# Soft mixture of a one-core four-layer kernel: unrolled schedule, statistics once, combine weights scaled in two halves

## The chip, the cores and the metric

One core of a Trainium2 chip runs the whole program. The time is the device time of one execution in microseconds (us), and the median of several runs is compared. Five engines work side by side and meet only through semaphores: TensorE (PE in the rows, its weight loads PEld), VectorE (DVE), ScalarE (ACT), GpSimd (POOL) and SyncE (SP), which here issues the DMAs.

## The reference, cut to what matters

Four layers of gated cross attention and a gated feed-forward part; x is (8, 512, 256). The change is in the feed-forward part of the second layer, a soft mixture of 64 experts (n) with 32 slots (p) each, 2048 slots in all:

```python
def _L1_ffn_ref(x, phi_w, phi_b, expert_w, expert_b):
    ...
    logits = (jnp.einsum('tzd,ed->tze', x, phi_w) + phi_b).reshape(t, z, n, p)
    D = jax.nn.softmax(logits, axis=3)
    C = jax.nn.softmax(logits, axis=2)
    X_tilde = jnp.einsum('tznp,tzd->npd', D, x)
    X_tilde = jnp.clip(X_tilde, -33000.0, 65000.0)
    mu = jnp.mean(X_tilde, axis=-1, keepdims=True)
    var = jnp.mean(jnp.square(X_tilde - mu), axis=-1, keepdims=True)
    X_tilde = (X_tilde - mu) * jax.lax.rsqrt(var + LN_EPS)
    X_tilde = jnp.tanh(X_tilde)
    Y_tilde = jnp.einsum('npd,ndH->npH', X_tilde, expert_w) + expert_b[:, None, :]
    Y = jnp.einsum('tznp,npH->tzH', C, Y_tilde)
    return Y
...
x = x + jnp.tanh(g_ffn[1]) * _L1_ffn_ref(_layernorm(x, axis=-1), L1_ffn_phi_w, L1_ffn_phi_b, L1_ffn_expert_w, L1_ffn_expert_b)
```

## The kernel before, in words

x stays in SBUF for the whole program (g.X, 128 partitions, 32 row tiles of 256 columns, four tiles t to each of the eight batches b). A stage runs as a block in which every engine has its own stream; at its end all engines meet. The soft mixture is `soft_moe_stage`, with three such blocks, which the prediction calls dispatch (tiles named l1a_), experts (l1b_) and combine (l1c_). Tiles named l1f_ are kept across them: phi split in a high and a low part (phi_h, phi_l), the bias in bfloat16 in three rows (biasb), the expert inputs and outputs XS.

The logits of a row tile are made in fp32r as three products per feature chunk (high by high, high by low, low by high: `split_products`, L1379) and one bfloat16 product for the bias (L1868); for that the normalised rows are turned by TensorE (L2050, L2340) and VectorE splits the turned chunk in XH (a cast, L1872) and XL (a subtraction, L1873).

**Dispatch** passes twice over all batches, each time for half of the slots, since the sums (acc, four banks of PSUM) hold 1024 slots. A unit of work is a tile of 128 tokens by 512 slots, eight to a batch. For each: logits by TensorE into one of four banks; VectorE takes the maximum of each expert's 32 slots (L1951) and subtracts it (L1953); ScalarE exponentiates (L2013); VectorE sums (L1961) and inverts (L1962); GpSimd multiplies (L2031); TensorE adds the products with the normalised rows to acc (L2095). Logits run three tiles ahead (LEAD) of the accumulation. The order on each engine is a loop over pairs of batches with register arithmetic for the semaphores' values. Between tiles VectorE does the next batch's layer norm in six pieces (`layer_norm_pieces`: moments L86 and L90, 19 small steps of an inverse root L57 to L65, normalising L99), two pieces behind each tile, and raises s_xn behind the third pair (L1999); TensorE waits for that before it turns the rows (L2050). The layer norm of a batch is computed here twice and in combine once more; each half begins with one that nothing covers, and computes three tiles more than there are (134 in all, of 128).

The stage opens with phi and the bias loaded on SP's queue; VectorE rounds the one bias row to bfloat16 three times, each time on what was left (L1931 to L1933), then makes phi_l (L1937), then does the first layer norm.

**Experts** turns 512 slots at a time, four turns. SP's queue carries four loads of expert weights (1 MB each), 16 of bias rows, and in each further turn the same again.

**Combine** takes one row tile of 128 tokens by all 2048 slots at a time, 32 of them. TensorE makes four banks of logits; VectorE reduces each over the experts (L2244), reduces the four results (L2246), subtracts (L2249); ScalarE exponentiates in two halves (L2310); VectorE sums 2048 columns by slot number (L2257) and inverts (L2258); GpSimd multiplies all 2048 columns (L2294) into CW, of which there is one; TensorE turns CW in sixteen transposes (L2359) through two banks, which ScalarE copies to CT in four copies (L2315); TensorE multiplies by XS (L2367); VectorE adds the gated result to x (L2282). In TensorE's order, logits of tile n + 1 stand ahead of the transposes and products of tile n. The turn of the next batch's rows (L2340) stands between the logits and the products of the batch's last tile but one; it waits for s_xn (L2278), and the next batch's first logits wait until VectorE has written the single XH and XL (L1874). The loop computes weights for a 33rd tile.

Two small classes, which exist before the change and are used by other stages, matter for the new code. `Ring` (L162) takes a list of named fills and hands out banks in turn: wait_room waits until the fill one ring earlier is emptied, wait_filled and wait_emptied for a fill itself, all against constants. `Patient` (L185) leaves out a wait for a value that the engine has already seen.

Of the kernel before, what the change touches and what calls it, by code (L numbers as in the profile page):

```python
# [12 lines left out]
ALU = mybir.AluOpType  # L13
# [6 lines left out]
P = 128  # L20
# [1813 lines left out]
def soft_moe_stage(nc, g, dr):  # L1834
# [14 lines left out]
    with ExitStack() as outer:  # L1849
# [20 lines left out]
        def columns(dve, ch, xh, xl, bank, done):  # L1870

            ch.link(nc.vector.tensor_copy(xh, bank))  # L1872
            ch.link(nc.vector.tensor_tensor(xl, bank, xh.bitcast(F32), ALU.subtract))  # L1873
            dve.sem_inc(done, 1)  # L1874


        with ExitStack() as ctx:
# [18 lines left out]
            BEFORE, PER_BATCH = DC + LEAD, DC + TILES
            HALF_FILLS = BEFORE + B * PER_BATCH
            dbanks = [ctx.enter_context(nc.psum_tensor(f"l1a_d{i}", [P, 512], F32)) for i in range(4)]
            acc = ctx.enter_context(nc.psum_tensor("l1a_acc", [P, 4, 512], F32))
            s_df, s_de = sem("d_filled"), sem("d_emptied")  # L1900
            s_w, s_v, s_xn = sem("weights"), sem("chain"), sem("xn")
            s_bias, s_phi = sem("bias"), sem("phi_hi")
            s_sub, s_exp, s_sum, s_dw, s_use = sem("shifted"), sem("exp"), sem("sums"), sem("weights_d"), sem("used")
            s_acc, s_out = sem("acc_full"), sem("acc_out")
            ngroup = QW // NP
            XT_AT = LEAD + 1
# [643 lines left out]
```

## Time and profile before

| | |
|---|---|
| median of 3 runs | 6021.31 us (6020.09 to 6023.70) |
| the profiled execution, its own time | 6013.37 us |
| its span | 6011.6 us |
| busy, share of the span | PE 87%, PEld 51%, DVE 67%, ACT 34%, POOL 23% |
| granted clock of TensorE, mean | 0.944 of full speed |
| instructions | 76283 |

Times in the rows are counted from the start of the span. A row of the order of time gives start, duration, engine, line and operation, what is written from what, and behind it in brackets how long the engine had been idle and what ended that. The median of a run without a profile stands 8 us above the profiled execution's own time.

### The profile page before, as it was taken

What the parts mean: (1) busy time and instruction counts of PE and PEld (TensorE: products, weight loads), DVE (VectorE), ACT (ScalarE), POOL (GpSimd) and SP (SyncE); (2) the same over time, 40 slices, a digit from 0 to 9 for tenths busy, and PEclk for the clock granted to TensorE, in tenths of its full rate; (3) what the DMA queues carried; (4) which work ended last, traced back from release to release, by engine and by line L of the source; (5) the groups of instructions that cost most, each with busy time, mean ns of one, the idle gap of its engine ahead of it and who ended that gap; (6) DMA issues with size and microseconds to landing.
All of it is one profiled execution on the core that took longest, in us unless ns stands there. A gap on an engine that the chain in (4) does not pass through costs nothing. (4 is left out here: it accounts for less than half of the span.)

```text
span 6011.6 us, 76283 instructions
## 1 busy us (share of the span) xinstructions
PE 5234.0 (87%) x26566; PEld 3079.6 (51%) x26696; DVE 4019.5 (67%) x8857; ACT 2018.3 (34%) x2528; POOL 1362.7 (23%) x765
## 2 busy tenths in 40 slices
PE   5999999987999878785888869999699989997887
PEld 2444444433444456563766633333488863433776
DVE  6666666545777677776777765555577676666777
ACT  1333333332433311110222225445444426665222
POOL 2555555520444312220222211111000011110000
PEclk9999999998999989897999979999899989998998
DMA  1000000000000000004000000000100000000000
GB/s 57 8 4 4 4 4 1 1 5 22 8 8 8 15 1 1 1 1 126 0 0 0 0 32 8 4 8 1 48 0 0 0 16 11 8 4 27 0 0 28
DMA packets 74480, 70.97 MB, mean 12 GB/s; under 512 B 12146, under 2 KB 69555, under 8 KB 73971
## 3 DMA queue, kind: packets, MB, share of 16 engines
q1 hardware_dynamic: 74228, 67.78, 3.6%
q8 instruction: 138, 2.26, 0.2%
q14 instruction: 114, 0.93, 0.1%
HBM read 63.57 MB, written 4.19 MB: 11 GB/s over the span
## 5 line engine op out<-in xcount | busy, mean ns | idle before, releaser
L397 POOL TENSOR_TENSOR l0x_SU<-l0x_SU,l0x_PT 128x1024 f32<-128x1024 f32 x192 | 458.6, 2389 | 186.5 <-ACT l0x_PT L531 170.2
L641 DVE TENSOR_REDUCE l0x_mpart<-l0x_d 128x1 f32<-128x512 f32 x512 | 328.7, 684 | 250.4 <-PE l0x_d L445 240.0
L1116 DVE CUSTOM_DVE_ANT_0 l2x_masked_scores<-l2x_d,l2x_mbn 128x512 bf16<-128x512 f32 x512 | 329.0, 688 | 145.3 <-PE l2x_d L934 143.6
L531 ACT ACTIVATE l0x_PT<-l0x_a 128x1024 f32<-128x1024 f32 x256 | 262.1, 1024 | 481.7 <-PE l0x_a L466 481.7
L1018 ACT ACTIVATE l2x_PT<-l2x_a 128x1024 f32<-128x1024 f32 x256 | 262.4, 1025 | 349.0 <-PE l2x_a L950 348.5
L1119 DVE TENSOR_REDUCE l3x_negm<-l3x_d 128x1 bf16<-128x512 f32 x512 | 325.3, 686 | 73.4 <-PE l3x_d L934 67.3
L1018 ACT ACTIVATE l3x_PT<-l3x_a 128x1024 f32<-128x1024 f32 x256 | 261.6, 1025 | 207.5 <-PE l3x_a L950 206.2
L2367 PE MATMUL l1c_d<-l1f_XS,l1c_CT 128*128 128x256 f32 x1024 | 257.3, 402 | 58.5 <-DVEq L1874 39.4
L477 PE MATMUL l0x_o<-l0x_PT,l0x_V 128*64 128x512 f32 x1024 | 286.1, 639 | 0.0
L2294 POOL TENSOR_TENSOR l1c_CW<-l1c_LC,l1c_r 128x2048 f32<-128x2048 f32 x33 | 152.0, 4607 | 560.5 <-DVE l1c_r L2258 560.5
L2095 PE MATMUL l1a_acc<-l1a_XN,l1a_DW 128*128 128x256 f32 x1024 | 251.4, 390 | 22.9 <-POOL l1a_DW L2031 19.4
L2013 ACT ACTIVATE l1a_LC<-l1a_LC 128x512 f32<-128x512 f32 x134 | 84.6, 632 | 553.9 <-DVEq L1956 553.9
L2031 POOL TENSOR_TENSOR l1a_DW<-l1a_LC,l1a_r 128x512 f32<-128x512 f32 x134 | 140.9, 1052 | 532.7 <-DVE l1a_r L1962 528.1
L2367 PEld LDWEIGHTS l1c_d<-l1f_XS,l1c_CT 128*128 128x128 f32 x1024 | 197.9, 201 | 93.3 <-issue 41.6
L638 DVE TENSOR_REDUCE l1x_negm<-l1x_d 128x1 bf16<-128x512 f32 x256 | 164.3, 686 | 104.9 <-PE l1x_d L445 95.1
L2095 PEld LDWEIGHTS l1a_acc<-l1a_XN,l1a_DW 128*128 128x128 f32 x1024 | 199.4, 196 | 50.2 <-POOL l1a_DW L2031 25.7
L1379 PE MATMUL l2f_d<-l2f_w2h,l2f_HH 128*128 128x256 f32 x768 | 217.1, 283 | 6.5 <-DVEq L1474 5.3
L1379 PE MATMUL l2f_d<-l2f_w2h,l2f_HL 128*128 128x256 f32 x768 | 215.6, 281 | 0.0
L1379 PE MATMUL l2f_d<-l2f_w2l,l2f_HH 128*128 128x256 f32 x768 | 215.5, 281 | 0.0
L2315 ACT COPY l1c_CT<-l1c_a 128x512 f32<-128x512 f32 x128 | 71.9, 586 | 405.9 <-PE l1c_a L2359 404.2
L531 ACT ACTIVATE l1x_PT<-l1x_a 128x1024 f32<-128x1024 f32 x128 | 131.1, 1024 | 196.4 <-PE l1x_a L466 196.2
L1545 ACT ACTIVATE l2f_HF<-l2f_a,l2f_b 128x512 f32<-128x512 f32 x192 | 132.3, 689 | 188.1 <-PE l2f_a L1379 183.9
(540 smaller groups left out, 13409.5 us busy)
## 6 DMA issues: line engine op xcount, KB each, us to landing
l1b_EW<-in_L_expert_w SPq DMA_DIRECT2D x16, 1024.0 KB, 8.4
X<-in_x SPq DMA_DIRECT2D x1, 4096.0 KB, 14.1
l0x_CN<-in_ctx SPq DMA_DIRECT2D x8, 512.0 KB, 3.8
l1x_CN<-in_ctx SPq DMA_DIRECT2D x8, 512.0 KB, 3.9
l2x_CN<-in_ctx SPq DMA_DIRECT2D x8, 512.0 KB
l3x_CN<-in_ctx SPq DMA_DIRECT2D x8, 512.0 KB
out<-X SPq DMA_DIRECT2D x1, 4096.0 KB, 13.5
l2f_HF<-in_L_W SPq DMA_DIRECT2D x6, 512.0 KB, 4.9
```

Source lines behind the costliest of these rows:

```text
L397: nc.gpsimd.tensor_tensor(total, so_far, PT[:, u % NPT, :, :], ALU.add).then_inc(s_su, 1)
L477: last = mm(bank_o[HALF * e:HALF * (e + 1), :], V[:, b % VB, kc, h * HALF:(h + 1) * HALF], PT[:, u % NPT, e, :], start=kc == 0, stop=kc == ...
L531: nc.scalar.activation(PT[:, u % NPT, :, :], bank[:, :, :], ACT.Exp).then_inc(A.emptied, 1)
L638: nc.vector.tensor_reduce(negm[:, p % 2, qc, HALF * e:HALF * e + 1], bank, AX.X, ALU.max, negate=True).then_inc(Dv.emptied, 1)
L641: nc.vector.tensor_reduce(mpart[:, p % 2, qc, e, kh:kh + 1], bank, AX.X, ALU.max).then_inc(Dv.emptied, 1)
L1018: nc.scalar.activation(PT[:, n % NPT, :, :], bank[:, :, :], ACT.Exp).then_inc(A.emptied, 1)
L1116: nc.vector.tensor_tensor_reduce(masked_scores[:, Dv.at[step] % 3, :], bank, mbn[:, qc, :], -1.0, 3e38, ALU.add, ALU.min, least).then_inc( ...
L1119: nc.vector.tensor_reduce(least, bank, AX.X, ALU.max, negate=True).then_inc(Dv.emptied, 1)
L1379: last = pe.matmul(out, a, b, start=k == 0, stop=stop and k == len(products) - 1, skip_group_check=stop)
L2095: last = pe.matmul(acc[:, i // 2, (i % 2) * D:(i % 2) * D + D], DW[:, (u * TILES + k) % RING, j * P:(j + 1) * P], XN2[:, u, t, :], start=F ...
L2294: nc.gpsimd.tensor_tensor(CW[:, :].rearrange("p (n q) -> p n q", q=NP), LC[:, t % 2, :].rearrange("p (n q) -> p n q", q=NP), r[:, :].unsqu ...
L2367: last = pe.matmul(out[:, 0:D], CT[:, t % 2, s, :], XS[:, s, :], start=s == 0, stop=s == SC - 1)
```

## The change

Only `soft_moe_stage` changes.

- The blocks of dispatch and combine are written out without loops: each engine goes through one list of steps p, and all waits are against constants (Ring, Patient).
- The mean and inverse root of all 32 row tiles are computed once, at the opening of dispatch (first batch 0, then the other seven together), and kept (mv, y). A batch is afterwards only normalised: in dispatch ahead of its turn by three steps, with three buffers XN3; in combine once per batch.
- XH and XL have two buffers for all stages; ScalarE writes XH, VectorE only XL.
- In dispatch the logits run six tiles ahead of the accumulation; VectorE's maximum, subtraction, sum and reciprocal in one step are those of tiles p, p - 1, p - 2 and p - 3. ScalarE empties acc. There are 128 tiles, both halves in one stream.
- The bias is loaded into three rows and split by GpSimd, beside VectorE's statistics. Phi is loaded in two DMAs.
- The first four loads of expert weights are issued at the end of dispatch's queue, not at the start of experts.
- In combine the transposes and products of tile p - 2 follow the logits of tile p. LC has three buffers, CW two. The scaling of a tile's weights is split: VectorE multiplies the lower 1024 columns, GpSimd the upper 1024; TensorE waits for each half by itself.

The core of the diff:

```diff
-XN = keep("XN", [P, T, D])
-XH, XL = keep("XH", [P, DC, S], F32R), keep("XL", [P, DC, S], F32R)
-st = statistics(nc, g, outer, "l1f_")
+XH, XL = keep("XH", [P, 2, DC, S], F32R), keep("XL", [P, 2, DC, S], F32R)
+mv, y = keep("mv", [P, B * T, 2]), keep("y", [P, B * T])
+EW = keep("EW", [P, T, EC * DC, HO])
+s_ew = [g.semaphore(f"l1f_experts{t}") for t in range(T)]
...
+    for c in range(DC):
+        sp.dma_start(phi[:, c, :], dr["L1_phiT"].rearrange("(c p) n -> c p n", p=P)[c]).then_inc(s_w[c], 16)
+    sp.wait_ge(s_brow, 1)
+    for row in (0, 32, 64):
+        sp.dma_start(brow[row:row + 1, :], dr["L1_phi_b"].rearrange("(o n) -> o n", o=1)).then_inc(s_brow, 16)
+    for t in range(T):
+        sp.dma_start(EW[:, t, :, :], ew_rows[:, t * EC * DC:(t + 1) * EC * DC, :]).then_inc(s_ew[t], 16)
...
+    def statistics_of(b0, b1):
+        n0, n1 = b0 * T, b1 * T
+        for n in range(n0, n1):
+            ch.step(nc.vector.bn_stats(six[:, n, :], g.X[:, n * D:(n + 1) * D]))
+        ch.settle()
+        for n in range(n0, n1):
+            ch.step(nc.vector.bn_aggr(mv[:, n, :], six[:, n, :]))
+        ch.settle()
+        for make in rsqrt_steps(nc, mv[:, n0:n1, 1], y[:, n0:n1], t_[:, n0:n1]):
+            ch.link(make())
...
+    def normalised(w):
+        if w >= 3:
+            dve.wait_ge(s_use, PER * (w - 2))
+        for t in range(T):
+            n = w % B * T + t
+            ch.step(nc.vector.tensor_scalar(XN3[:, w % 3, t, :], g.X[:, n * D:(n + 1) * D], mv[:, n, 0:1],
+                                            y[:, n:n + 1], ALU.subtract, ALU.mult))
+        ch.settle()
+        dve.eng.sem_inc(s_xn, 1)
+    statistics_of(0, 1)
+    normalised(0)
+    statistics_of(1, B)
     for c in range(DC):
         dve.wait_ge(s_phi, c + 1)
+        ch.link(nc.vector.tensor_tensor(phi_l[:, c, :], phi[:, c, :], phi_h[:, c, :].bitcast(F32),
+                                        ALU.subtract))
+    dve.eng.sem_inc(s_phl, 1)
+    for p in range(-4, N + 3):
+        if (p + 7) % PER == 0 and 0 < (p + 7) // PER < 2 * B:
+            normalised((p + 7) // PER)
+        if 0 <= p < N:
+            Dv.wait_filled(dve, ("lg", p))
+            ch.step(nc.vector.tensor_reduce(m[:, p % RING, :], in_slots(Dv.bank(("lg", p))[:, :]), AX.X, ALU.max))
+            after["max", p] = ch.n
+        n = p - 1
+        if 0 <= n < N:
+            dve.wait_ge(s_v, after["max", n])
+            if n >= RING:
+                dve.wait_ge(s_dw, n - RING + 1)
+            nc.vector.tensor_tensor(in_slots(LC[:, n % RING, :]), in_slots(Dv.bank(("lg", n))[:, :]),
+                                    m[:, n % RING, :].unsqueeze(2).to_broadcast([P, ngroup, NP]),
+                                    ALU.subtract).then_inc(Dv.emptied, 1)
+        w = turn_at(p)
+        if w is not None:
+            for c in range(DC):
+                dve.wait_ge(s_xh, w * DC + c + 1)
+                nc.vector.tensor_tensor(XL[:, w % 2, c, :], Dv.bank(("xT", w, c))[:, :],
+                                        XH[:, w % 2, c, :].bitcast(F32), ALU.subtract).then_inc(Dv.emptied, 1)
+        n = p - 2
+        if 0 <= n < N:
+            dve.wait_ge(s_exp, n + 1)
+            ch.step(nc.vector.tensor_reduce(r[:, n % RING, :], in_slots(LC[:, n % RING, :]), AX.X, ALU.add))
+            after["sum", n] = ch.n
+        n = p - 3
+        if 0 <= n < N:
+            dve.wait_ge(s_v, after["sum", n])
+            nc.vector.reciprocal(r[:, n % RING, :], r[:, n % RING, :]).then_inc(s_sum, 1)
...
+    for parts in (((0, 65),), ((32, 64), (64, 65)), ((64, 65),)):
+        for p0, p1 in parts:
+            nc.gpsimd.tensor_copy(biasb[p0:p1, :], brow[p0:p1, :]).then_inc(s_pch, 1)
+        links += len(parts)
+        pool.wait_ge(s_pch, links)
+        if parts[0][0] < 64:
+            for p0, p1 in parts:
+                nc.gpsimd.tensor_tensor(brow[p0:p1, :], brow[p0:p1, :], biasb[p0:p1, :],
+                                        ALU.subtract).then_inc(s_pch, 1)
+            links += len(parts)
+            pool.wait_ge(s_pch, links)
+    pool.eng.sem_inc(s_bias, 1)
...
+    for p in range(-4, N + LEAD):
+        w = turn_at(p)
+        if w is not None:
+            pe.wait_ge(s_xn, w + 1)
+            for c in range(DC):
+                step = ("xT", w, c)
+                Dv.wait_room(pe, step)
+                for t in range(T):
+                    last = nc.tensor.transpose(Dv.bank(step)[:, t * P:(t + 1) * P],
+                                               XN3[:, w % 3, t, c * P:(c + 1) * P], g.ident[:, :])
+                last.then_inc(Dv.filled, 1)
+        if 0 <= p < N:
+            step = ("lg", p)
+            w, k = p // PER, p % PER
+            pe.wait_ge(s_phl, 1)
+            pe.wait_ge(s_bias, 1)
+            Dv.wait_emptied(pe, ("xT", w, DC - 1))
+            Dv.wait_room(pe, step)
+            logits_of(nc.tensor, Dv.bank(step)[:, :], XH[:, w % 2, :, :], XL[:, w % 2, :, :], k // 2,
+                      w // B * 2 + k % 2).then_inc(Dv.filled, 1)
+        n = p - LEAD
+        if n >= 0:
+            w, k = n // PER, n % PER
+            half, q = w // B, k % 2
+            if n % (N // 2) < 2:
+                for i in (2 * q, 2 * q + 1):
+                    if half:
+                        pe.wait_ge(s_out, i + 1)
+                    nc.tensor.matmul(acc[:, i, :], zeros[:, 0:P], zeros[:, :], start=True, stop=False,
+                                     skip_group_check=True)
+            pe.wait_ge(s_dw, n + 1)
...
+        n = p - 1
+        if 0 <= n < N:
+            dve.wait_ge(s_exp, 2 * n + 2)
+            if n >= 2:
+                dve.wait_ge(s_cw, n - 1)
+            ch.link(nc.vector.tensor_reduce(r[:, n % 2, :], by_slot(LC[:, n % 3, :]), AX.X, ALU.add))
+            ch.link(nc.vector.reciprocal(r[:, n % 2, :], r[:, n % 2, :]))
+            dve.eng.sem_inc(s_rec, 1)
+            if n >= 2:
+                A.wait_filled(dve, ("cT", n - 2, QB4 - 1))
+            nc.vector.tensor_tensor(CW[:, n % 2, 0:SL // 2].rearrange("p (n q) -> p n q", q=NP),
+                                    LC[:, n % 3, 0:SL // 2].rearrange("p (n q) -> p n q", q=NP),
+                                    r[:, n % 2, :].unsqueeze(1).to_broadcast([P, NE // 2, NP]),
+                                    ALU.mult).then_inc(s_cw1, 1)
+        if 0 <= p < N:
+            for q in range(QB4):
+                dve.wait_ge(s_lg, p * QB4 + (q + 1))
+                ch.step(nc.vector.tensor_reduce(m4[:, p % 2, :, q], by_slot(lg[q][:, :]), AX.X, ALU.max))
+            ch.settle()
+            ch.link(nc.vector.tensor_reduce(m[:, p % 2, :], m4[:, p % 2, :, :], AX.X, ALU.max))
+            if p >= 3:
+                dve.wait_ge(s_cw, p - 2)
+                dve.wait_ge(s_cw1, p - 2)
+            for q in range(QB4):
+                nc.vector.tensor_tensor(LC[:, p % 3, q * QW:(q + 1) * QW].rearrange("p (n q) -> p n q", q=NP),
+                                        lg[q][:, :].rearrange("p (n q) -> p n q", q=NP),
+                                        m[:, p % 2, :].unsqueeze(1).to_broadcast([P, QW // NP, NP]),
+                                        ALU.subtract).then_inc(s_sub, 1)
...
+        n = p - BEHIND
+        if n >= 0:
+            Dv.wait_filled(dve, ("out", n))
...
+    pool = Patient(pool)
+    for n in range(N):
         pool.wait_ge(s_rec, n + 1)
+        if n >= 2:
+            A.wait_filled(pool, ("cT", n - 2, QB4 - 1))
+        nc.gpsimd.tensor_tensor(CW[:, n % 2, SL // 2:SL].rearrange("p (n q) -> p n q", q=NP),
+                                LC[:, n % 3, SL // 2:SL].rearrange("p (n q) -> p n q", q=NP),
+                                r[:, n % 2, :].unsqueeze(1).to_broadcast([P, NE // 2, NP]),
+                                ALU.mult).then_inc(s_cw, 1)
...
+        for q in range(QB4):
+            turned(p - BEHIND, q)
+            if q % 2:
+                exps(p, q // 2)
...
+        n = p - BEHIND
+        if n >= 0:
+            for q in range(QB4 + 1):
+                if q < QB4:
+                    pe.wait_ge(s_cw1 if q < QB4 // 2 else s_cw, n + 1)
+                    step = ("cT", n, q)
+                    A.wait_room(pe, step)
```

## Rows read from the trace of the kernel before

**Rows 1.** Windows (span, then busy us and count by engine, PEclk, DMA share, GB/s).

```profile
2088.70:2743.00 654.30, 503.17 (x2081) 392.35 (x2116) 512.41 (x1188) 88.32 (x136) 140.85 (x134) 0.89 0.01 4
2743.00:2820.00 77.00, 30.29 (x288) 18.79 (x288) 40.99 (x164) 4.22 (x4) 0.00 (x0) 0.63 0.79 246
2820.00:3455.00 635.00, 540.34 (x2507) 425.59 (x2532) 462.17 (x710) 136.88 (x194) 152.03 (x33) 0.94 0.00 0
```

**Rows 2.** TensorE's waits in dispatch, then combine (us in total, times, longest).

```profile
PE l1a_d L2050 <- DVEq L1999: 73.1, 16, 5.1
...
PE l1c_d L2367 <- DVEq L1874: 39.4, 8, 5.2
PE l1c_d L2340 <- DVEq L2278: 14.9, 8, 2.1
```

**Rows 3.** TensorE in order of time, dispatch (start, us).

```profile
2301.74 1.95 PE L2050 MATMUL l1a_d<-ident,l1a_XN 128*128 128x128 f32 x8 [3.62 <-DVEq L1999]
...
2316.03 1.89 PE L2095 MATMUL l1a_acc<-l1a_XN,l1a_DW 128*128 128x256 f32 x8
...
2319.38 1.89 PE L2095 MATMUL l1a_acc<-l1a_XN,l1a_DW 128*128 128x256 f32 x8
...
2336.57 1.97 PE L2050 MATMUL l1a_d<-ident,l1a_XN 128*128 128x128 f32 x8 [4.85 <-DVEq L1999]
```

**Rows 4.** VectorE in order of time, dispatch.

```profile
2316.23 0.69 DVE L1951 TENSOR_REDUCE l1a_m<-l1a_d 128x16 f32<-128x512 f32 x1 [0.64 <-PE l1a_d L1868]
...
2318.70 0.25 DVE L1962 RECIPROCAL l1a_r<-l1a_r 128x16 f32<-128x16 f32 x1
...
2334.23 2.15 DVE L99 TENSOR_SCALAR l1a_XN<-X,l1f_mv,l1f_y 128x256 f32 x4
```

**Rows 5.** TensorE in order of time, combine.

```profile
3223.70 0.59 PE L1379 MATMUL l1c_lg<-l1f_phi_h,l1f_XH 128*128 128x512 f32 x1
...
3239.38 0.58 PE L1379 MATMUL l1c_lg<-l1f_phi_h,l1f_XH 128*128 128x512 f32 x1
...
3253.60 3.72 PE L2367 MATMUL l1c_d<-l1f_XS,l1c_CT 128*128 128x256 f32 x16 [1.70 <-ACT l1c_CT L2315]
...
3256.97 0.59 PE L1379 MATMUL l1c_lg<-l1f_phi_h,l1f_XH 128*128 128x512 f32 x1
```

**Rows 6.** VectorE in order of time, combine.

```profile
3224.21 0.48 DVE L2282 SCALAR_TENSOR_TENSOR X<-l1c_d,tg,X 128x256 f32 x1
...
3235.80 3.72 DVE L2257 TENSOR_REDUCE l1c_r<-l1c_LC 128x32 f32<-128x2048 f32 x1 [1.67 <-ACT l1c_LC L2310]
...
3239.56 0.35 DVE L2258 RECIPROCAL l1c_r<-l1c_r 128x32 f32<-128x32 f32 x1
...
3247.86 2.48 DVE L2244 TENSOR_REDUCE l1c_m<-l1c_lg 128x32 f32<-128x512 f32 x4
```

**Rows 7.** GpSimd and VectorE side by side, two attention stages.

```profile
178.12 5.14 POOL L397 TENSOR_TENSOR l0x_SU<-l0x_SU,l0x_PT 128x1024 f32<-128x1024 f32 x2
...
178.25 2.78 DVE L659 TENSOR_TENSOR l0x_AT<-l0x_OS,l0x_RB 128x512 f32<-128x512 f32 x1
...
3559.67 1.28 POOL L846 TENSOR_TENSOR l2x_F<-l2x_F 128x512 f32<-128x512 f32 x1 [30.22 <-DVEq L1109]
3559.71 0.69 DVE L1116 CUSTOM_DVE_ANT_0 l2x_masked_scores<-l2x_d,l2x_mbn 128x512 bf16<-128x512 f32 x1 [0.18 <-PE l2x_d L934]
```

**Rows 8.** GpSimd's groups by form (count, then busy us, mean ns, idle before).

```profile
L2294 POOL TENSOR_TENSOR l1c_CW<-l1c_LC,l1c_r 128x2048 f32<-128x2048 f32 x33 | 152.0, 4607 | 560.5 <-DVE l1c_r L2258 560.5
...
L853 POOL CAST l2x_HI<-l2x_F 128x512 fp32r<-128x512 f32 x32 | 19.6, 611 | 102.2 <-PE l2x_a L918 101.0
```

**Rows 9.** Opening of dispatch in order of time.

```profile
2109.68 4.62 DVE L1937 TENSOR_TENSOR l1f_phi_l<-l1a_phi,l1f_phi_h 128x2048 fp32r<-128x2048 f32 x2
...
2128.21 0.80 PE L1379 MATMUL l1a_d<-l1f_phi_h,l1f_XH 128*128 128x512 f32 x1 [2.27 <-DVEq L1874]
```

**Rows 10.** First turn of the experts in order of time.

```profile
2762.30 1.42 DVE L2163 TENSOR_TENSOR l1f_XS<-l1b_d,l1b_EB 128x256 f32 x4 [6.71 <-DMA l1b_EB<-in_L_expert_b]
```

More of the change, by code:

```diff
@@ L1903, in soft_moe_stage @@
[L1903 to L1906, printed above, removed]
+            m, r = sb("m", [P, RING, QW // NP]), sb("r", [P, RING, QW // NP])
+            six, t_ = sb("six", [P, B * T, 6]), sb("t", [P, B * T])
+            PER = T * 2
+            N = 2 * B * PER
+            ngroup = QW // NP
+            fills = []
+            for n in range(-4, N):
+                if (n + 4) % PER == 0 and n + 4 < N:
+                    fills += [("xT", (n + 4) // PER, c) for c in range(DC)]
+                if n >= 0:
+                    fills.append(("lg", n))
@@ new lines, in soft_moe_stage @@
+            Dv = Ring(g, [ctx.enter_context(nc.psum_tensor(f"l1a_d{i}", [P, 512], F32)) for i in range(4)], "l1a_d", fills)
+            acc = ctx.enter_context(nc.psum_tensor("l1a_acc", [P, 4, 512], F32))
+            s_w, s_v, s_xn, s_xh = [sem(f"weights{c}") for c in range(DC)], sem("chain"), sem("xn"), sem("x_hi")
+            s_bias, s_phi, s_phl, s_brow = sem("bias"), sem("phi_hi"), sem("phi_lo"), sem("bias_rows")
+            s_exp, s_sum, s_dw, s_use = sem("exp"), sem("sums"), sem("weights_d"), sem("used")
@@ L2117, in soft_moe_stage @@
             dbanks = Banks(g, [ctx.enter_context(nc.psum_tensor(f"l1b_d{i}", [P, 512], F32)) for i in range(4)], "l1b_d", DC + T)
-            s_ew, s_eb, s_v, s_xn = [sem(f"experts{t}") for t in range(T)], sem("bias"), sem("chain"), sem("slots")
+            s_eb, s_v, s_xn = sem("bias"), sem("chain"), sem("slots")
             s_th = sem("tanh")
@@ new lines, in _, with normalised @@
+                ch = Chain(dve, s_v)
+                dve = Patient(dve)
+                ch.eng = dve
+                def normalised(b):
+                    if b:
+                        Dv.wait_filled(dve, ("xT", b - 1, DC - 1))
+                    for t in range(T):
+                        n = b * T + t
+                        ch.step(nc.vector.tensor_scalar(XN[:, t, :], g.X[:, n * D:(n + 1) * D], mv[:, n, 0:1],
+                                                        y[:, n:n + 1], ALU.subtract, ALU.mult))
+                    ch.settle()
+                    dve.eng.sem_inc(s_xn, 1)
@@ L2312, in turned @@
[L2312 to L2328 removed]
+                    act.wait_ge(s_sub, n * QB4 + (half + 1) * QB4 // 2)
@@ L2371, in _ @@
[L2371 to L2384 removed]
+                pe = Patient(pe)
```

457 lines of the change are left out of this document (143 added, 314 removed).

## Prediction

> **What bounds the kernel now.** I cut the span into the three parts of the soft mixture: dispatch (l1a) 654.3 us, experts (l1b) 77.0, combine (l1c) 635.0 [rows 1]. Nothing outside them is touched, so the sum is made there alone. In dispatch and combine TensorE has the largest share of busy time but is granted only 0.89 and 0.94 of its clock, so something makes it pause. The waits name it [rows 2]: in dispatch 73.1 us over 16 waits for VectorE's semaphore at L1999 (the next batch's normalised rows), in combine 39.4 us over 8 for the transposed rows (L1874) and 14.9 over 8 for the normalised ones (L2278). TensorE's own order of time shows what lies between the waits: in dispatch one tile costs 3.35 us (accumulations at 2316.03 and 2319.38) while VectorE still waits 0.64 us per tile, so a tile away from the turn is already TensorE-bound; a batch takes 34.8 us between two turns, with 4.85 us idle before the second [rows 3, 4]. In combine a tile costs 15.68 us when nothing is late (3223.70 to 3239.38) and 17.59 when the third copy of the combine weights is late (3239.38 to 3256.97, with the 1.70 us wait) [rows 5].
>
> **Dispatch.** Removed: per batch and half the statistics and the 19-step inverse root, and one of two VectorE passes per transposed chunk (ScalarE writes XH). VectorE keeps per tile three passes of 0.69 us (one shown) and a reciprocal of 0.25 [rows 4], about 2.7 us with gaps, per batch four normalisings (2.15 us at most, since that row includes a stall) and two subtractions: 8 x 2.7 + 2.2 + 1.4 = 25 us against TensorE's 8 x 3.35 + 1.2 = 28.0 (a turn's eight transposes show 1.97 us after the pause [rows 3], half of that at the full clock; I take 1.2 between). Rows are normalised three tiles before the turn, and logits run six tiles ahead of the accumulation with four banks, so no wait of TensorE's is near. It becomes the bound: 16 x 28.0 = 448 us. The six logits tiles that were computed for nothing at the ends of the halves go with the openings. Four more for filling the pipeline at a slow clock, two for the middle, where ScalarE empties four banks between accumulations that logits cover, four for the last copies: 458. ScalarE gains 16 x 2 copies and 8 of acc, VectorE loses them; ScalarE has 88 us of work in 654 [rows 1].
>
> The opening is not shortened. Before, first logits come at 2128.21 [rows 9], 39.5 us after the stage starts. Afterwards VectorE does the statistics while phi loads, but the bias is split on GpSimd: four casts and three subtractions of 2048 columns. The rows have a cast of 512 columns at 0.611 us, so 2.4 each, and a 2048-column product at 4.6 [rows 8]: 9.8 + 13.8 = 23.5 us from the landing of the bias rows at about 2098. That is 2122. But GpSimd then holds VectorE up. At 178.25 a VectorE product of 512 columns with both inputs in SBUF took 2.78 us where passes of 512 columns take 0.69 [rows 4], while GpSimd's of 178.12 ran [rows 7]. While GpSimd's chain lasts, each small step of the inverse root waits out one instruction; three or four steps get through, the others (3 us) and phi_l's low parts (4.62 us [rows 9]) follow: first logits at about 2130, 41 us after the start. Bounds: 2118 if GpSimd's chain cost nothing, 2137 if all seven took 4.6 and the same tail followed. The stage takes 41 + 458 = 499: **155 us less**. Its queue on SP gets three rows of bias and the first four expert loads, hidden: dispatch moves 4 GB/s [rows 1].
>
> **Experts.** The four loads no longer stand ahead of the 16 bias loads, which come 6 us earlier; VectorE waited 6.71 us for them in the first turn [rows 10], but TensorE's last product lands only 2 us before that turn's end. **2 us less.**
>
> **Combine.** Unrolled, one tile deeper. In a step TensorE does logits p, then transposes and products of tile p-2, and VectorE begins its next step when that output is full. Relative to TensorE's next logits VectorE's output add starts at 0.51 us (3224.21 after 3223.70), the sum over slots at 0.9, lasts 3.72, reciprocal to 5.0 [rows 5, 6]. Now VectorE and GpSimd are released together for their halves. VectorE's half, 1024 columns, is by phi_l's row (2 x 2048 columns in 4.62) 1.16 us [rows 9]; GpSimd's is half of 4.61, 2.3 us [rows 8].
>
> Here the change meets its own collision. Both read LC and r in SBUF. In an unrolled stage with the same form (a semaphore from VectorE, then GpSimd's instruction and VectorE's own next one) GpSimd starts at 3559.67 and VectorE at 3559.71 [rows 7]: GpSimd is first. So I expect VectorE's half to wait out GpSimd's 2.3 us and end at 8.6 instead of 6.4. The Trainium skill, "SBUF — State Buffer", section "SBUF: two separate sides", says that the pair of ports that VectorE and GpSimd share is an exclusive lock for a whole instruction, taken by whichever starts first, and that a VectorE op with two SBUF inputs takes it; the trace agrees (2.78 us for 0.69). By that rule the halves run one after the other; if they ran side by side, the sum would be rival 1's.
>
> What follows 8.6 is in the rows already: in the tile of 3239.38 the row maxima started at +8.48 (3247.86) [rows 6]. There the exponential came between the second and third copies on ScalarE, TensorE stood 1.70 us and the tile took 17.59 [rows 5]. The change's ScalarE order is the same (two copies, exponential, two copies, exponential). So **17.6 us per step**, and in a step with a turn 2.3 more (the transposes, room for the second one, XL ahead of the sum, for which VectorE now waits until ScalarE has written XH): a batch 3 x 17.6 + 19.9 = 72.7, hardly less than before, (635 - 31 for the opening) / 8 = 75. VectorE's total, 3.72 + 0.35 + 3.5 + 2.48 + 0.3 + 2.5 + 0.5 and the turn's share of 1.2, is 14.5, under 17.6.
>
> End to end: the opening loses 6.5 us (statistics, two casts), after which logits 0, sum, scale and logits 2 follow one another: logits 2 at 31 us. Then 30 steps x 17.6 = 528, seven turns x 2.3 = 16, two spreads without logits 18.5 (15.68 less 6.4 each), slow clock 2.5, last add 0.5: 597. Before, one tile too many was computed (33 products for 32 tiles [rows 8]) and the next stage waited for it, to 3455. 635 - 597 = **37 us less** (1 off for rounding the start).
>
> **Sum.** 155 + 2 + 37 = 194 from 6013.4, the profiled execution: 5819. The timed runs lie 8 us above it (6021.3), so I forecast 5826.
>
> **Rivals.**
> 1. *VectorE gets its half in first.* GpSimd then ends at 8.7, but nothing waits for it, maxima start at 6.5 and the third copy is ready 0.2 us before TensorE needs it: 15.7 per step, 18 with a turn. 30 x 1.9 + 7 x 0.2 + 1 = 60 us less: 5766. For it: the two starts lie only 0.04 us apart, in one stage. Against: that row has GpSimd first.
> 2. *Dispatch keeps a stall at the turn*, because copies on ScalarE queue behind exponentials or the rings are shorter than I count. At half of the idle and slow time now paid (about 7 us per batch x 16 / 2 = 56): 5882. Against: ScalarE is idle six sevenths of the time.
> 3. *Slower: the unrolled streams of instructions arrive too slowly.* Loops repeat short code; after the change TensorE's two stages are some 8900 instructions in a row (2081 + 2116 + 2507 + 2532 by rows 1 less the extra tile). The gain is gone when each costs 22 ns more (194 / 8900); at 30 ns 6093. Against: the attention stages of this kernel are unrolled, and no such pause shows in the l2x rows [rows 7].
> 4. *The change does nothing*, if the statistics had been hidden: excluded as far as the 73.1 us of waits [rows 2] are real, which fall with them.
>
> **How the numbers follow.** Forecast 0.72, rival 1 0.14, rival 2 0.09, rival 3 0.03, no change 0.02. A measurement tells 0.2% (12 us) from nothing. Range: below, rival 1 and the opening's lower bound, 5766 - 12, rounded to 5755; above, the forecast with the opening's upper bound (+7), a step of 18.8 us if the wait for GpSimd and the whole half fall on TensorE (+36), together 5869, rounded to 5870. The likeliest case alone: 5805 to 5850. Faster: 0.72 + 0.14 + 0.09 = 0.95; same 0.02; slower 0.03.
>
> **What would show it.** Dispatch at 499 us with a clock near 1.0, 28 us per turn, no wait of TensorE's for a normalising; first logits 41 us in, with small VectorE steps of several us before. In combine VectorE's half at about 3.5 us instead of 1.2, starting with or after GpSimd's, and one 1.7 us wait of TensorE's on ScalarE's copy per tile: 17.6 per step. If VectorE's half takes 1.2 us, rival 1. If turns are over 30 us apart in dispatch, rival 2. If TensorE's start-to-start is over 0.23 us within a tile with nothing awaited, rival 3. Wrong altogether if combine takes longer than 635 us.

## The result, and the profile after

The changed kernel takes **5816.5 us** (5814.7 to 5817.7), the kernel before, timed beside it, 6020.7: a ratio of 0.9662, 95% interval 0.9645 to 0.9679. The forecast was 5826, "faster" with 0.95. The profiled execution took 5817.7 (span 5815.9), before 6013.4 (6011.6): 195.7 us less, forecast 194.

The stages are cut at the first VectorE instruction of each part. The windows of the changed kernel (dispatch, experts, combine; columns as in [rows 1]):

```profile
2090.98:2579.92 488.94, 447.86 (x2058) 357.50 (x2058) 343.40 (x714) 105.88 (x170) 157.79 (x137) 0.96 0.04 14
2579.92:2655.06 75.14, 30.35 (x288) 18.94 (x288) 41.47 (x165) 4.22 (x4) 0.00 (x0) 0.61 0.64 196
2655.06:3259.47 604.41, 522.07 (x2496) 409.42 (x2496) 445.73 (x464) 139.48 (x208) 76.21 (x33) 0.97 0.00 1
```

Against 654.3, 77.0 and 635.0 [rows 1] that is 165, 2 and 31 us less. The forecast had 155, 2 and 37. The stages ahead, untouched, took 2.1 us more this time, which takes the sum of 198 to 195.7. So dispatch gained 10 us more than forecast and combine 6.5 less, and the two misses cancel in part.

TensorE's longest waits in the three stages (us in total, times, longest), to be held against [rows 2]:

```profile
PE l1c_d L2355 <- ACT l1c_CT L2301: 67.1, 62, 2.5
...
PE l1a_d L1379 <- DVE l1f_XL L1978: 27.5, 1, 27.5
PE l1a_d L2055 <- DVEq L1949: 10.0, 1, 10.0
```

In dispatch the 73.1 us of waits for normalised rows are gone but for the opening (the last two rows). In combine the two old waits have made room for another: that for ScalarE's copies, 19.0 us in the kernel before, is now 67.1. TensorE's turns in dispatch, in order of time, answer to [rows 3]: no wait stands ahead of them, and they are 27.63 us apart.

```profile
2192.74 1.04 PE L2055 MATMUL l1a_d<-ident,l1a_XN 128*128 128x128 f32 x8
...
2220.37 1.04 PE L2055 MATMUL l1a_d<-ident,l1a_XN 128*128 128x128 f32 x8
```

A step of combine, all engines in order of time (TensorE's step begins at 3185.98, the next at 3203.68, **17.70 us** later):

```profile
3190.70 0.35 DVE L2241 RECIPROCAL l1c_r<-l1c_r 128x32 f32<-128x32 f32 x1
...
3191.19 2.38 POOL L2279 TENSOR_TENSOR l1c_CW<-l1c_LC,l1c_r 128x1024 f32<-128x1024 f32 x1 [15.32 <-DVEq L2242]
3191.20 3.45 DVE L2245 TENSOR_TENSOR l1c_CW<-l1c_LC,l1c_r 128x1024 f32<-128x1024 f32 x1
...
3194.57 2.47 DVE L2252 TENSOR_REDUCE l1c_m<-l1c_lg 128x32 f32<-128x512 f32 x4
...
3198.72 1.06 ACT L2293 ACTIVATE l1c_LC<-l1c_LC 128x1024 f32<-128x1024 f32 x1 [4.38 <-DVE l1c_LC L2259]
3199.68 1.05 ACT L2301 COPY l1c_CT<-l1c_a 128x512 f32<-128x512 f32 x2
3200.30 0.48 PE L2355 MATMUL l1c_d<-l1f_XS,l1c_CT 128*128 128x256 f32 x1 [1.75 <-ACT l1c_CT L2301]
```

To be read downwards: GpSimd starts its half 0.01 us ahead of VectorE; VectorE's equal half lasts 3.45 us; the maxima start 8.59 us into the step, the exponential at 3198.72, the third and fourth copies behind it, and TensorE has stood 1.75 us. The forecast said 3.5, 8.6, 1.7 and 17.6.

### The profile page after: what moved, and what is told of

It is laid out like the page before. It is cut to its first block and busy times, and to the rows that moved or that the text cites. A ratio compares the mean times of both kernels' runs of the same rounds, so it can differ in the third digit from the quotient of the medians.

```text
span 5815.9 us, 72284 instructions
## 1 busy us (share of the span) xinstructions
PE 5169.5 (89%) x26602; PEld 3030.5 (52%) x26602; DVE 3833.9 (66%) x8137; ACT 2037.4 (35%) x2576; POOL 1303.7 (22%) x767
## 5 line engine op out<-in xcount | busy, mean ns | idle before, releaser
L531 ACT ACTIVATE l0x_PT<-l0x_a 128x1024 f32<-128x1024 f32 x256 | 262.1, 1024 | 480.9 <-PE l0x_a L466 480.9
L2355 PE MATMUL l1c_d<-l1f_XS,l1c_CT 128*128 128x256 f32 x1024 | 251.0, 395 | 67.1 <-ACT l1c_CT L2301 67.1
L2279 POOL TENSOR_TENSOR l1c_CW<-l1c_LC,l1c_r 128x1024 f32<-128x1024 f32 x32 | 76.1, 2378 | 599.2 <-DVEq L2242 599.2
L531 ACT ACTIVATE l1x_PT<-l1x_a 128x1024 f32<-128x1024 f32 x128 | 131.1, 1024 | 196.4 <-PE l1x_a L466 196.2
L934 PE MATMUL l3x_d<-l3x_KQA 32*128 32x512 f32 x512 | 158.1, 502 | 29.5 <-DVE l3x_negm L1119 14.1
```

What stands on the lines that cost most here:

```text
L531: nc.scalar.activation(PT[:, u % NPT, :, :], bank[:, :, :], ACT.Exp).then_inc(A.emptied, 1)
L934: mm(out[:, 0, :], KQA[rows, s, 1, qc * P:(qc + 1) * P], KQA[rows, s, 0, :], start=True, stop=True).then_inc(Dv.filled, 1)
L2355: last = nc.tensor.matmul(Dv.bank(("out", n))[:, 0:D], CT[:, n % 2, s, :], XS[:, s, :], start=s == 0, stop=s == SC - 1)
```

## The experiments

All start from the changed kernel. Stage times are those of the cut above, one profiled execution each; where dispatch or combine is untouched it repeats within 1.2 us (dispatch 488.9 to 489.9, combine 604.4 to 605.6). The times of the changed kernel, c_dve and best are medians of four runs, the others are single runs.

| run | dispatch | combine | time | what is edited |
|---|---|---|---|---|
| changed kernel | 488.9 | 604.4 | 5816.5 | |
| c_dve | 489.0 | 560.3 | 5801.1 | VectorE scales all |
| c_pool | 489.1 | 527.3 | 5765.3 | GpSimd scales all |
| c_turns | 489.0 | 531.9 | 5745.4 | halves one after the other |
| c_1536 | 489.8 | 589.1 | 5805.6 | 1536 and 512 columns |
| c_act | 489.9 | 530.6 | 5750.2 | copies ahead of exponentials |
| c_pool_pad | 489.8 | 527.3 | 5743.9 | c_pool, VectorE's program as long as before |
| d_stats | 523.7 | 605.5 | 5858.2 | statistics anew, in one piece |
| d_spread | 494.7 | 604.6 | 5822.3 | statistics anew, over four tiles |
| d_late | 539.0 | 605.3 | 5870.8 | rows normalised at the turn |
| d_both | 638.9 | 605.6 | 5972.8 | statistics and normalising at the turn |
| o_nobias | 481.5 | 604.5 | 5809.8 | bias only rounded |
| best | 483.9 | 528.3 | 5735.7 | c_pool_pad and a shorter opening |

### Combine: who holds whom up

The theory: VectorE's and GpSimd's halves can't run together. Its rival: VectorE's form, with a broadcast operand (one reciprocal per slot number, read again for every expert), is slow by itself.

```diff
 c_dve
-nc.vector.tensor_tensor(CW[:, n % 2, 0:SL // 2]..., LC[:, n % 3, 0:SL // 2]..., ...[P, NE // 2, NP]), ALU.mult)
+nc.vector.tensor_tensor(CW[:, n % 2, 0:SL]..., LC[:, n % 3, 0:SL]..., ...[P, NE, NP]), ALU.mult)
...
 c_pool
-nc.vector.tensor_tensor(CW[:, n % 2, 0:SL // 2]...
-nc.gpsimd.tensor_tensor(CW[:, n % 2, SL // 2:SL]...
+nc.gpsimd.tensor_tensor(CW[:, n % 2, 0:SL]...
...
 c_turns
-pool.wait_ge(s_rec, n + 1)
-if n >= 2:
-    A.wait_filled(pool, ("cT", n - 2, QB4 - 1))
+pool.wait_ge(s_cw1, n + 1)
```

> The changed kernel, but in combine VectorE scales all 2048 columns and GpSimd has nothing to do there. My theory (the two halves take turns: VectorE's half of 3.45 us is 1.16 of its own and the wait for GpSimd's 2.38): VectorE's product takes 2 x 1.16 = 2.3 us for twice the columns, the row maxima start 1.1 us earlier in the step, TensorE's 1.7 us wait for the third copy falls to about 0.6, a step takes 16.5 instead of 17.7, and the pause of 2.5 us behind which the products run at the low clock (5.41 instead of 3.72 us, in five of the seven turns) gets shorter than that: combine 31 x 1.2 + 5 x 1.7 = 45 us less than 604.4, about 560; time about 5772. Rival (the product with a broadcast operand costs VectorE 3.4 ns a column by itself, whatever GpSimd does): 6.9 us, VectorE's work in a step goes from 14.5 to 18, the step to 18.3 or more, combine to 625, time 5837.

> The changed kernel, but in combine GpSimd scales all 2048 columns, as before the change (the split undone, the rest kept). My theory: GpSimd's product takes 4.6 us from about 5.2 to 9.9 us of the step, VectorE goes from the reciprocal to the row maxima, which read PSUM and are not held up, at 5.3 instead of 8.7; the exponential comes before TensorE asks for the third copy, the 1.7 us wait disappears, 15.7 us per step and no low clock at a turn: combine 31 x 2.0 + 8 = 70 us less than 604.4, about 535; time 5747. The weights are needed only 6.4 us into the next step, so a longer product costs nothing. If instead VectorE's maxima or subtractions (which write LC in SBUF) are held up while GpSimd's 4.6 us product runs, they take several us instead of 2.5, and the step stays at 17.7 or rises; 604 or more.

> The changed kernel, but GpSimd's half waits until VectorE's half is done (instead of for the reciprocal), so that they can't meet. My theory: VectorE's half takes 1.16 us instead of 3.45 and ends 6.4 us into the step; GpSimd's half of 2.4 follows beside the maxima, which read PSUM; no wait for the third copy, 15.7 us per step: combine about 535, time 5747. If VectorE's half still takes 3.4 us (the form itself is slow), 604 or a little more. If the maxima are then held up by GpSimd's half instead (over 4 us for the four), the wait has only moved: 604.

> The changed kernel, but VectorE scales 1536 columns and GpSimd 512, released together as in the change. Taking turns: GpSimd 1.2 us, VectorE 1.2 + 1.73 = 2.9 us, so the step is 0.55 us shorter than 17.7: combine about 587 or, if the low clock at the turns goes too, 579. If both share the bandwidth instead and VectorE runs at a third of its speed beside GpSimd: 1.73 + 0.8 = 2.5 us. If VectorE's form is slow by itself: 5.2 us, step 19.4, combine 655.

The instructions that write CW, grouped (duration in ns, min/median/max, first and last start). c_dve:

```profile
L2243 DVE TENSOR_TENSOR l1c_CW<-l1c_LC,l1c_r x32: 2291/2292/2294, 2676.6 to 3199.8; 128x2048 f32<-128x2048 f32 x32
```

c_turns:

```profile
L2245 DVE TENSOR_TENSOR l1c_CW<-l1c_LC,l1c_r x32: 1224/1225/1227, 2675.7 to 3170.6; 128x1024 f32<-128x1024 f32 x32
L2277 POOL TENSOR_TENSOR l1c_CW<-l1c_LC,l1c_r x32: 2342/2360/2374, 2677.0 to 3171.9; 128x1024 f32<-128x1024 f32 x32
```

c_1536:

```profile
L2279 POOL TENSOR_TENSOR l1c_CW<-l1c_LC,l1c_r x32: 1260/1291/1299, 2678.2 to 3230.1; 128x512 f32<-128x512 f32 x32
L2245 DVE TENSOR_TENSOR l1c_CW<-l1c_LC,l1c_r x32: 2864/2896/2904, 2678.2 to 3230.2; 128x1536 f32<-128x1536 f32 x32
```

VectorE alone needs 1.22 us for 1024 columns and 2.29 for 2048: **for all columns it takes a third less time than for half of them beside GpSimd** (3.45). The slow form is ruled out. With 1536 columns it takes 2.90, which is GpSimd's 1.29 and 1.61 for its own (2.5 were expected of shared bandwidth). GpSimd's half, released with VectorE's, is hardly slower than behind it (median 2.38 against 2.36 us). So VectorE waits out a whole instruction of GpSimd's. The Trainium skill, "SBUF — State Buffer", section "SBUF: two separate sides", says that VectorE and GpSimd share one pair of ports as an exclusive lock for a whole instruction; these runs agree with it (3.45 us is 2.38 and 1.07 more).

What the step makes of it followed the expectations: combine 560.3 (expected 560), 527.3 (535), 531.9 (535), 589.1 (587). In c_turns the maxima start 1.15 us after VectorE's half has started and are not held up by GpSimd's, nor are they in c_pool by its product of 4.6 us (median 0.683 us each, 0.676 in the changed kernel). c_turns in order of time:

```profile
2994.72 1.23 DVE L2245 TENSOR_TENSOR l1c_CW<-l1c_LC,l1c_r 128x1024 f32<-128x1024 f32 x1
2995.87 2.48 DVE L2252 TENSOR_REDUCE l1c_m<-l1c_lg 128x32 f32<-128x512 f32 x4
...
2996.03 2.36 POOL L2277 TENSOR_TENSOR l1c_CW<-l1c_LC,l1c_r 128x1024 f32<-128x1024 f32 x1 [13.28 <-DVE l1c_CW L2245]
```

The *times* did not follow in two of the four: c_dve came out at 5801.1 and not 5772, c_pool at 5765.3 and not 5740 by its own combine. That is taken up below.

The collision was in the kernel before too, in the same stage. In its combine GpSimd's product of all 2048 columns met the inverse root's small steps of 0.16 us, twice per batch:

```profile
3108.81 4.62 POOL L2294 TENSOR_TENSOR l1c_CW<-l1c_LC,l1c_r 128x2048 f32<-128x2048 f32 x1 [14.29 <-DVE l1c_r L2258]
...
3108.99 4.46 DVE L63 TENSOR_TENSOR l1f_t<-l1f_t,l1f_mv 128x4 f32<-128x4 f32 x1
```

Sixteen such steps, of 2.85 or 4.46 us, held VectorE up for 56 us of that stage. Computing the statistics once took them away. What that was worth in combine no run shows: none puts the statistics back there.

The second half of the stall is an order on ScalarE:

```diff
 for q in range(QB4):
     turned(p - BEHIND, q)
-    if q % 2:
-        exps(p, q // 2)
+exps(p, 0)
+exps(p, 1)
```

> The changed kernel with the split as it is (both halves released together), but in combine ScalarE makes all four copies of the turned weights before the two exponentials of the newer tile, not two copies, exponential, two copies, exponential. My theory of the second half of the stall (the third copy stands behind an exponential that is not ready): VectorE's half still takes 3.45 us and ends at 8.7, but no copy waits for it; TensorE's 1.7 us wait disappears, 15.7 us per step, no low clock at the turns: combine about 532, like the run in which the halves could not meet. VectorE, with 14.5 us of work, still fits. Rival: VectorE's 3.45 us delays TensorE by the chain itself (exponentials later, then the sum over slots, then the next weights): the step stays at 17 or more, combine over 580.

Combine takes 530.6 (expected 532) with both halves still 3.45 and 2.38 us. The wait for copies falls from 67.1 us to:

```profile
PE l1c_d L2355 <- ACT l1c_CT L2301: 9.8, 32, 0.3
```

So the lock alone costs no more than the 3 us between c_act and c_pool; lock and order together cost over 70. Either repair, keeping the halves apart (c_turns, c_pool) or the other order on ScalarE, brings the step to 15.7 us, and no product behind a turn runs slow any more.

### Dispatch: amount of work or its place

```diff
 d_stats
 if (p + 7) % PER == 0 and 0 < (p + 7) // PER < 2 * B:
+    statistics_of((p + 7) // PER % B, (p + 7) // PER % B + 1)
     normalised((p + 7) // PER)
...
 d_late
-if (p + 7) % PER == 0 and 0 < (p + 7) // PER < 2 * B:
-    normalised((p + 7) // PER)
+if (p + 4) % PER == 0 and 0 < (p + 4) // PER < 2 * B:
+    normalised((p + 4) // PER)
```

> The changed kernel, but in dispatch VectorE computes moments and inverse root of the batch anew ahead of each normalising (as often as the kernel before did, 5.5 us per batch by the opening's rows: 1.4 + 0.4 + 3.7). It tells what computing the statistics once is worth by itself. If the amount of VectorE's work is what the prediction made of it (25 us of 28 per batch), 25 + 5.5 = 30.5 and dispatch takes 489 + 16 x 2.9 = 535. My theory now, by the changed kernel's trace: VectorE waits 8 us per batch for logits, so 5.5 more fit, except for a short stall where they come in one piece: 27.6 to 29 us per turn, dispatch 489 to 510. The gain came then from the order (normalised three tiles ahead, logits six ahead), not from the smaller amount.

> The changed kernel, but in dispatch a batch is normalised in the very step in which TensorE wants to turn it, not three steps earlier; everything else stays, the statistics are still computed once. My theory (the place of the normalising in VectorE's order is what costs): TensorE waits at each turn until VectorE has finished the step before and 2.2 us of normalising, about 3.2 us, and runs some time at the low clock behind it, so 32 to 33 us per turn instead of 27.6, dispatch 489 + 15 x 5 = 560. Rival (the amount of work on VectorE was what mattered): VectorE has time to spare, so the turn stays within 1 us of 27.6 and dispatch under 505.

> The changed kernel, but in dispatch the batch's moments and inverse root are computed anew and the rows normalised, both in the step in which TensorE wants to turn them. Alone, repeating the statistics (in one piece, three tiles ahead) cost 1.9 us per turn and normalising late 3.2. If they add up (5.1), a turn takes 32.7 us and dispatch 489 + 77 = 566. My theory: they don't, since now all 5.5 us of the statistics stand in TensorE's wait: 27.6 + 3.2 + 5.5 = 36.3, and something for the low clock behind a pause of 8 us: 36 to 38.5 per turn, about the 36.2 of the kernel before; dispatch 620 to 650. Then the statistics were dear only because of their place ahead of the turn.

> The changed kernel, but in dispatch the batch's statistics are computed anew as in the run that did it in one piece (29.5 us per turn), here spread over the four tiles ahead of the normalising (1.4, 1.4, 1.2 and 1.5 us). What is still open is whether the 1.9 us per turn there are the price of the amount or of the lump. My theory: of the lump. A tile leaves VectorE about 1 us of waiting, and the ring and the lead of the logits carry the half microsecond beyond it, so TensorE never waits and the turn takes 27.6 to 27.9: dispatch 489 to 494. Then computing the statistics once is worth nothing by itself in this order of work. Rival (the amount counts): 29.5 per turn again, dispatch 519 to 524.

Turn to turn, where nothing else disturbs: 27.6 us in the changed kernel, 29.5 in d_stats, 27.8 in d_spread, 30.2 or 31.8 in d_late, 37.5 in d_both. d_stats missed both expectations (510 at most, or 535). d_late took 539.0 and not 560, 1.4 us per turn less than expected, since in most turns the 2.40 us pause is not followed by the low clock (transposes 1.09 us in nine of fourteen, 1.97 in four). The windows 2200 to 2500 of the changed kernel, and then of d_spread, with each batch's statistics computed in both halves as before:

```profile
2200.00:2500.00 300.00, 300.00 (x1393) 240.20 (x1392) 209.62 (x411) 68.87 (x113) 91.58 (x87) 1.00 0.00 1
```

```profile
2200.00:2500.00 300.00, 299.61 (x1378) 238.53 (x1377) 276.61 (x703) 65.32 (x109) 89.62 (x85) 1.00 0.00 1
```

VectorE is busy 276.6 of 300 us instead of 209.6, and TensorE still works through. **Computing the statistics once is worth 0.2 us per turn in this order of work**, and 5.8 us over the whole of dispatch, since the first turns and the middle are disturbed more; in one lump 1.9 per turn. In d_both TensorE's wait at a turn is 7.35 us and the clock drops (transposes 1.97 us instead of 1.04). The turn then takes at least as long as the old kernel's (34.8 in [rows 3], mostly 35 to 38 over its stage):

```profile
2334.51 1.97 PE L2056 MATMUL l1a_d<-ident,l1a_XN 128*128 128x128 f32 x8 [7.35 <-DVEq L1949]
```

So in the new schedule the statistics cost 0.2 us per turn spread out, 1.9 in a lump three tiles ahead, and 6 to 7 directly ahead of the rows that TensorE waits for (37.5 against d_late's 31.8 or 30.2). That their place made them dear in the old kernel too is the likely reading of its 73.1 us of waits [rows 2], not shown by a run of that kernel. Not tried: the shorter lead of the logits, and loops instead of unrolled code.

### The opening

```diff
-for parts in (((0, 65),), ((32, 64), (64, 65)), ((64, 65),)):
+for parts in (((64, 65),),):
```

> The changed kernel without the second and third part of the bias: GpSimd rounds one row to bfloat16 and makes no subtraction, so the logits get a bias that is only rounded; the output changes a little. Theory (in the opening GpSimd's chain of 20 us in SBUF holds up VectorE): the four steps on the 28 row tiles' moments that took 2.54, 3.92, 1.92 and 1.95 us (seven others of the same size took 0.18 to 0.19) all fall to their own time, so phi's low part starts 7.9 us earlier and first logits come 30 us after the stage's start instead of 38.1. Dispatch 481. Rival: those steps were slow for their own reasons (first use of an operation), then first logits stay at 38.

The changed kernel's opening, in order of time:

```profile
2109.30 8.21 POOL L2031 TENSOR_TENSOR l1a_brow<-l1a_brow,l1f_biasb 32x2048 f32<-32x2048 f32 x2
2110.85 2.54 DVE L57 TENSOR_SCALAR l1f_mv<-l1f_mv 128x28 f32<-128x28 f32 x1
2113.43 0.18 DVE L58 TENSOR_SCALAR l1a_t<-l1f_mv 128x28 int32<-128x28 int32 x1
2113.64 3.92 DVE L59 TENSOR_SCALAR l1f_y<-l1a_t 128x28 int32<-128x28 int32 x1
...
2129.04 0.77 PE L1379 MATMUL l1a_d<-l1f_phi_h,l1f_XH 128*128 128x512 f32 x1 [27.52 <-DVE l1f_XL L1978]
```

The same steps in o_nobias:

```profile
2109.80 0.18 DVE L57 TENSOR_SCALAR l1f_mv<-l1f_mv 128x28 f32<-128x28 f32 x1
...
2110.24 0.18 DVE L59 TENSOR_SCALAR l1f_y<-l1a_t 128x28 int32<-128x28 int32 x1
...
2120.16 0.77 PE L1379 MATMUL l1a_d<-l1f_phi_h,l1f_XH 128*128 128x512 f32 x1 [19.69 <-DVE l1f_XL L1978]
```

First logits 30.2 us into the stage instead of 38.1 (expected 30), dispatch 481.5 (481). The step of 3.92 us was one of 0.18 waiting for GpSimd. (The aggregation, 1.95 us for 28 small instructions, was not held up; the expectation had wrongly counted it among the four.)

### Where 25 us went in a stage that nobody touched

In c_pool the third layer's feed-forward part (l2f) took 648.4 us instead of 623.5. VectorE's waits at the loop's start there (us, times, longest), in c_pool and then, over as long a stretch, in c_pool_pad:

```profile
DVE l2f_L L1330 <- issue: 36.9, 14, 3.4
```

```profile
DVE l2f_L L1330 <- PE l2f_d L1576: 4.2, 7, 0.6
```

At the start of each of seven passes VectorE stood up to 3.4 and some 2 us with nothing awaited. The page of the profile counts the packets that load instructions (queue, packets, MB, share), c_pool and then c_pool_pad, which has the changed kernel's count:

```profile
q14 instruction: 126, 1.02, 0.1%
```

```profile
q14 instruction: 91, 0.75, 0.0%
```

```diff
 c_pool_pad
-(no instruction in place of VectorE's half)
+nc.vector.memset(spare[:, :], 0.0).then_inc(s_cw1, 1)
```

> The run in which GpSimd scales all 2048 columns (combine 527.3 us), but where VectorE's half stood there is now an instruction that sets one spare column to zero (0.06 us), so that VectorE's program is as long as in the changed kernel. That run lost 25 us in an untouched stage, the feed-forward part of the third layer (l2f, 648.4 instead of 623.5 us), where VectorE paused 3.4 and 2.0 us with nothing awaited at the start of each pass of its loop, and 35 more packets of instructions were loaded (126 instead of 91). Theory: VectorE's loop lies at another address once its program has become shorter ahead of it, and part of it is then loaded anew in each pass; with the old length l2f takes 623.5 again, packets of instructions 91, and the time is 5816.5 - 77 = 5740. Rival: it comes from the moment at which the later stage starts (its clock falls otherwise); then l2f stays at 648 and the time at 5765.

Thirty-two instructions of 0.06 us in combine take 25.1 us off l2f, two stages later (648.4 to 623.3). (The time, 5743.9 and not 5740, has 2.6 us more in l3f, which, c_dve apart, lies between 481 and 488 us in these kernels.) The moment at which l2f starts is not what decides: 3993.4 in c_pool, 3995.8 in the padded kernel, 3990.8 to 4224.5 in the others, all of which take 623 to 625. Shown, with one execution of each, is that VectorE's instructions ahead of the loop decide; that it is through the loop's address is the likeliest reading, not shown. c_dve, which also shortens VectorE's program, has 125 packets and loses 27 us in l3f; that one was not padded.

### A version faster than both

```diff
 (beside c_pool_pad:)
-statistics_of(1, B)
 for c in range(DC):
     dve.wait_ge(s_phi, c + 1)
...
 for p in range(-4, N + 3):
+    if p == -3:
+        statistics_of(1, B)
...
-for p0, p1 in parts:
+for p0, p1 in parts[-1:]:
     nc.gpsimd.tensor_tensor(brow[p0:p1, :], brow[p0:p1, :], biasb[p0:p1, :],
                             ALU.subtract).then_inc(s_pch, 1)
```

> The padded run with GpSimd scaling all columns, and a shorter opening of dispatch: VectorE makes phi's low part and the first turned rows before the statistics of the other seven batches, and GpSimd leaves out the second subtraction on the rows 32 to 63, whose result nothing reads (4.1 us). Theory: GpSimd's chain ends 24.5 us after the stage's start instead of 28.5, VectorE's low part, though it meets GpSimd's instructions, is ready before that, so first logits come at about 25 to 27 instead of 38.1; VectorE then finishes the statistics at about 34 and takes the first maximum there instead of at 41.4: dispatch 482 (7 us less), combine 527, time 5740 - 7 = 5733. If GpSimd's chain is itself drawn out by VectorE's (each taking the port in turn), the gain is 3 or less: 5737. If the loops of later stages fall on other addresses, 25 us come on top: 5758.

**5735.7 us** (5734.8 to 5738.8), ratio 0.9525 to the kernel before (0.9509 to 0.9541), against 0.9662 of the change. First logits come at 28.4, not 25 to 27, since the chains draw each other out, in both directions:

```profile
2099.44 9.90 DVE L1955 TENSOR_TENSOR l1f_phi_l<-l1a_phi,l1f_phi_h 128x2048 fp32r<-128x2048 f32 x2
...
2101.21 5.98 POOL L2032 TENSOR_TENSOR l1a_brow<-l1a_brow,l1f_biasb 65x2048 f32<-65x2048 f32 x1
```

(alone 4.62 [rows 9] and, in the changed kernel, 4.06). Dispatch falls by 5.0 us instead of 7. Nearly all of the gain over the change is the split undone (76 of 81 us).

## Why the prediction was right, step by step

- **Dispatch, TensorE as the bound: right.** No wait for normalising is left, and it is busy 447.86 us. Mis-sized was the turn: 27.62 us instead of 28.0 (16 x 0.4 = 6 us), because the turn adds about 0.9 to eight tiles and not 1.2. VectorE's load was mis-sized too, without effect: "25 us" per batch; the trace has 209.6 / 300 x 27.6 = 19 busy, and it could take 5.5 more.
- **What dispatch gains from: named too broadly.** The prediction put all of VectorE's removed work into the gain. d_spread shows that the statistics removed from dispatch are worth little beside the new order (5.8 us of 165), d_late and d_both that the place is worth 3 us per turn for the normalising, and 10 when the statistics stand there too.
- **The opening: right mechanism, 3 us too long.** 38.1 us instead of 41. GpSimd's subtractions took 4.1 us, not 4.6, and its casts 1.9, not 2.4; its chain ended 28.5 us into the stage. Three small steps waited it out, as foreseen.
- **Experts: right,** 75.1 us, 2 less.
- **Combine, the collision: right.** 3.45 us (3.5), wait 1.7 (1.7), step 17.7 (17.6). c_dve, c_turns, c_1536 and c_act confirm each link. Rival 1, VectorE first, is what c_turns makes of the kernel; there the step is 15.7 and the time 5745. The prediction rested the collision on a VectorE row of another stage; the old combine's own steps of 4.46 us were nearer evidence.
- **Combine, the turn: the mis-sized term.** "In a step with a turn 2.3 more" is 2.05 for the turn itself, but in five of seven turns the third copy is 2.5 us late and the sixteen products behind that pause take 5.41 us instead of 3.72: another 1.7. The sum of the seven is 5 x 3.74 + 2 x 2.05 = 23 and not 16. With 0.09 on each step (2.6) and 1.5 more at the stage's end, the sum was 10.8 us too small; 2.4 came back because logits 2 start 28.6 us into the stage and not 31, 0.5 because the slow clock cost 2.0 and not 2.5. Of the 7.9 left, 1.3 had been allowed for when 635 - 597 was written as 37. TensorE in order of time:

```profile
3090.43 3.72 PE L2355 MATMUL l1c_d<-l1f_XS,l1c_CT 128*128 128x256 f32 x16 [2.53 <-ACT l1c_CT L2301]
...
3163.23 5.41 PE L2355 MATMUL l1c_d<-l1f_XS,l1c_CT 128*128 128x256 f32 x16 [2.53 <-ACT l1c_CT L2301]
```

- **From the profiled execution to the median:** 8 us were added (7 in the sum as written: 5819 and 8 are 5827), since the median before stood above its profiled execution. After, it stands 1.2 below. That is most of the 9.5 us by which 5826 was too high.
- **Rivals 2, 3 and 4** are out: no stall at the turn, products 0.23 us apart, and a gain. But rival 3's matter, the loading of instructions, did come up in two of the experiments: not in the unrolled code, but, as far as the packets tell, in a later loop.

## What to carry to other kernels

Before you split an elementwise product with two SBUF inputs between VectorE and GpSimd, look at when both start: released together, VectorE's part lasted as long as both, and either engine alone was better here. Put work that has slack on GpSimd (its 4.6 us were needed 6.6 us into the next step), at a moment when VectorE reads PSUM. When VectorE prepares rows for TensorE, ask first where that work stands in its order; less of it may be worth little. And compare kernels stage by stage: an edit that changes the length of one engine's program can move an untouched loop by 25 us.

## What the runs showed of the hardware

- VectorE beside GpSimd, both with SBUF inputs: 3.45 us for 1024 columns that take 1.22 alone, and 0.18 us steps on 28 columns that take up to 3.92. GpSimd in turn waits when VectorE is first (5.98 for 4.06). Reductions and subtractions that read PSUM (0.68 us each beside 4.6 us of GpSimd's, in c_pool) and the moments (28 in 9.25 us in the changed kernel, 9.24 in o_nobias, where GpSimd's chain is one cast) are not held up.
- The same pause of TensorE's does not always cost the same: behind 2.5 us sixteen products took 5.41 us five times and 3.72 twice; in c_1536, behind 2.0 us, 5.4 six times and 3.7 twice; in c_dve, behind 1.4 us, 3.7 all seven times. In this stretch, which begins with the slow products, the granted clock is 0.68, a mean of its two levels (1.2 and 2.4 GHz):

```profile
3016.00:3021.30 5.30, 5.30 (x17) 4.38 (x18) 0.00 (x0) 1.32 (x2) 0.00 (x0) 0.68 0.02 3
```

- A loop on VectorE can pause 3.4 and 2.0 us per pass with nothing awaited, while 35 more packets of instructions are loaded; 32 tiny instructions two stages earlier end it.
